# Attention loop of a fused transformer tower: longer software pipeline, 64-row score products, float32 values in column strips

### What is the reference?

```python
h = h + _L0_attn_ref(_layernorm(h, axis=-1), ...)
# in _L0_attn_ref: q, k, v come from two-stage projections of the normed rows; half of q and k is rotated
scores = jnp.einsum('bhqd,bhkd->bhqk', q, k) * scale
scores = jnp.where(causal[None, None], scores, -jnp.inf)
att = jax.nn.softmax(scores, axis=-1)
y = jnp.einsum('bhqk,bhkd->bhqd', att, v)
return y @ Wc
```

### What was edited?

- The front now works on `b + 2` (normed rows, `q` and `k` projections, rotation, split) and on `b + 1` (transposes of the split parts, `v`); the output projection works on `b - 2`.
- Both score products take 64 rows of the contraction for one head: the two heads of a pair of slots stand on rows 0 to 63 and 64 to 127 of `qT` and `kT`, and their products go to two different banks, alternating. `kT` before had two 128-row forms with zeros in one half. The number of 128-column products in `scores_for_max` rises from 8 of 256 to 16 of 128; in `scores_t` it stays at 16, each on 64 rows, as do those with `pick`.
- The mask product is gone from `scores_t`. GpSimd writes zeros over the masked probabilities after the exponential (`affine_select`, twice 128x1024 float32 in a step, in place). Two further rows of each slot carry a term that is large and negative where the key's block of 8 positions is later than the query's.
- The probabilities and `v` are float32 and not split. `v` is the stationary side: 16 products of 128 columns, each writing 32 partitions of `tail`, four strips of partitions in turn. The result stands transposed, so a copy (ACT) and four transposes (`back`) bring it back.
- The first norm is made by ACT instead of DVE, the copy of `kT` by ACT alone, the high parts of `q` by DVE instead of ACT.

The diff, cut to its core:

```diff
+            def pair_products(left, right, half):
+                for j in range(4):
+                    i = 4 * half + j
+                    for c, o in enumerate(parity_banks(half)):
+                        rows_of = slice(SLOT * c, SLOT * (c + 1))
+                        mm(o[:, j * P:(j + 1) * P], left[rows_of, i, :], right[rows_of, i, :],
+                           start=j == 0, stop=False, skip_group_check=True)
...
             def scores_t(b, p, half):
...
-                    x = mm(o.rearrange("q (h k) -> q h k", h=4), ident_bf[:, :],
-                           mask_kq[:, :].unsqueeze(1).to_broadcast([P, 4, P]), start=False, stop=True,
-                           skip_group_check=True)
+                pair_products(kT[p], qT[p], half)
+                for j in range(4):
+                    for c, o in enumerate(parity_banks(half)):
+                        rows_of = slice(SLOT * c, SLOT * (c + 1))
+                        x = mm(o[:, j * P:(j + 1) * P], pick[rows_of, 8 * half + 4 * c + j, :], mT[rows_of, :],
+                               start=False, stop=j == 3, skip_group_check=True)
...
-            def values(b, p, half):
-                pe.wait_ge(p_lo[half], at(b, 1))
...
-                    mm(o, ph[:, 0, h, :], vv[p][:, 0, h, :], start=True, stop=False)
-                    mm(o, ph[:, 0, h, :], vv[p][:, 1, h, :], start=False, stop=False)
-                    x = mm(o, ph[:, 1, h, :], vv[p][:, 0, h, :], start=False, stop=True)
+            def values(b, p):
+                for half in range(2):
+                    pe.wait_ge(masked[half], at(b, 1))
+                pe.wait_ge(v_saved, at(b, 1))
+                pe.wait_ge(ynT_saved, b)
+                for h in range(H):
+                    g, j = divmod(h, 4)
+                    x = mm(tail[32 * j:32 * j + 32, g * P:(g + 1) * P], vv[p][:, h, :], pT[:, place(h), :],
+                           start=True, stop=True, skip_group_check=True)
+                x.then_inc(pv_done, 1)
+            def back(b):
+                pe.wait_ge(yT_saved, at(b, 1))
...
+                for g in range(4):
+                    x = tr(front[:, g * P:(g + 1) * P], yT[:, g, :], ident[:, :])
...
TensorE's step:
+                scores_for_max(b, p, 0)
+                if next1: qk_t(at(b, 1))
+                scores_for_max(b, p, 1)
+                if last1: values(at(b, -1), 1 - p)
+                if last2: out_proj(at(b, -2))
+                if next2: xhat_t(at(b, 2))
+                if next1: v(at(b, 1), 1 - p)
+                max_t(b)
+                if last1: back(at(b, -1))
+                if next2: qk(at(b, 2), p)
+                scores_t(b, p, 0)
+                scores_t(b, p, 1)
+                if last1: yn_t(at(b, -1))
...
VectorE's step:
+                row_max(b, 0)
+                if next1: save_qT(at(b, 1), 1 - p)
+                row_max(b, 1)
+                split_max(b)
+                if next2: low_xT(at(b, 2), p)
+                if last2: add_attention(at(b, -2)); stats(at(b, -2), s_stats2)
+                if last1: divide(at(b, -1))
+                if next2: rope(at(b, 2)); split_qk(at(b, 2))
...
ScalarE's step:
+                if next2: norm1(at(b, 2))
+                if next1: save_kT(at(b, 1), 1 - p)
+                if next2: high_xT(at(b, 2), p)
+                if last1: save_yT(at(b, -1))
+                if next1: save_v(at(b, 1), 1 - p)
+                save_mT(b)
+                if next2: save_qk(at(b, 2))
+                exp(b, 0)
+                exp(b, 1)
+                if last1: save_ynT(at(b, -1))
...
GpSimd:
+            for b in range(NB):
+                for half in range(2):
+                    gp.wait_ge(exp_done[half], b + 1)
+                    p = pT[:, 8 * half:8 * half + 8, :]
+                    gp.affine_select(out=p, in_=p, pattern=[[0, 8], [1, P]], compare_op=ALU.is_ge, fill=0.0, base=0,
+                                     channel_multiplier=-1).then_inc(masked[half], 1)
```

More of the change, by code:

```diff
@@ L56, with place @@
 VSCALE = 64.0
-LIFT = 7.0
 WSCALE = 64.0
 MASKED = -1e30
+BLOCK, FAR = 8, 32768.0
+def place(h):
+    return h // 8 * 8 + h % 2 * 4 + h % 8 // 2
 def at(base, n):
@@ L122, in build @@
         xhat = sb("xhat", [P, C])
-        xT = sb("xT", [P, 2, CT, P], F16)
+        xT = [sb(f"xT{i}", [P, 2, CT, P], F16) for i in range(2)]
+        nmr = sb("nmr", [P, NB])
         qk = sb("qk", [P, 2 * H, DH])
@@ L130, in build @@
         qT = [sb(f"qT{i}", [P, HP, P], F16) for i in range(2)]
-        kT = [sb(f"kT{i}", [P, HP, 2, P], F16) for i in range(2)]
-        vv = [sb(f"vv{i}", [P, 2, H, DH + 1], F16) for i in range(2)]
+        kT = [sb(f"kT{i}", [P, HP, P], F16) for i in range(2)]
         negmax = sb("negmax", [P, H])
@@ L137, in build @@
         pT = sb("pT", [P, H, P])
-        ph = sb("ph", [P, 2, H, P], F16)
-        lift = sb("lift", [P, 1])
+        hot = sb("hot", [P, 2, NB, P], F16)
+        vv = [hot[:, i, 0:NB // 2].rearrange("p b q -> p (b q)").bitcast(F32).rearrange("p (h d) -> p h d", h=H)
+              for i in range(2)]
+        yT = sb("yT", [P, 4, P])
         rden = sb("rden", [P, H])
@@ L172, in build @@
         hot_hi = [sb(f"hot_hi{i}", [P, NB, ST], F16) for i in range(2)]
-        hot_lo = [ph[:, i] for i in range(2)]
+        hot_lo = [hot[:, i] for i in range(2)]
         token_of = sb("token_of", [P, E, ST], U32)
@@ L186, in build @@
         got = [sb(f"got{i}", [P, ST, ROW]) for i in range(2)]
-        gT = [kT[0][:, 4 * i:4 * i + 4, :, :].rearrange("p i j k -> p (i j k)").rearrange("p (k s) -> p k s", k=CT)
-              for i in range(2)]
+        gT = [kT[i][:, :, :].rearrange("p i k -> p (i k)").rearrange("p (k s) -> p k s", k=CT) for i in range(2)]
         tmp = qT[0][:, :, :].rearrange("p i k -> p (i k)").bitcast(F32).rearrange("p (i c) -> p i c", i=2)
@@ L369, in _ @@
                 ld(stage[:, 8 * j * C:8 * (j + 1) * C], a["wdT"][:, 8 * j * C:8 * (j + 1) * C], ld_down[j])
-            for dst, n in [(ident[:, :], "ident"), (raw[:, 0, :], "mask_qk"), (raw[:, 1, :], "mask_kq"),
-                           (raw[:, 2, :], "lower"),
+            for dst, n in [(ident[:, :], "ident"), (raw[:, 0, :], "mask_qk"), (raw[:, 1, :], "lower"),
+                           (flat(later_block[:, :, :]), "later_block"),
                            (flat(cos_t[:, :, :]), "cos"), (flat(sin_t[:, :, :]), "sin"),
@@ L452, in project, with qk, v @@
                         pe.wait_ge(xT_lo, at(b, 1))
-                    x = mm(o, xT[:, i, k, :], wqkv[:, j, k, cols], start=n == 0, stop=n == len(split_terms) - 1)
+                    x = mm(o, xT[p][:, i, k, :], wqkv[:, j, k, cols], start=n == 0, stop=n == len(split_terms) - 1)
                 return x
-            def qk(b):
+            def qk(b, p):
                 pe.wait_ge(xT_hi, at(b, 1))
[L458 to L464, removed]
+                pe.wait_ge(kT_saved, 2 * b)
+                pe.wait_ge(h2_ready, at(b, -3))
+                project(qk_ps[:, :], b, p, slice(0, 2 * C)).then_inc(qk_ready, 1)
+            def v(b, p):
+                pe.wait_ge(xT_hi, at(b, 1))
+                pe.wait_ge(v_saved, b)
+                project(v_ps[:, 0:C], b, p, slice(2 * C, 3 * C)).then_inc(v_ready, 1)
             def qk_t(b):
-                pe.wait_ge(parts_ready, at(b, 1))
-                pe.wait_ge(q_lo, at(b, 1))
+                pe.wait_ge(parts_ready, at(2 * b, 2))
+                pe.wait_ge(xT_lo, 2 if isinstance(b, int) and b == 0 else at(b, 1))
+                pe.wait_ge(qT_saved, 2 * b)
+                pe.wait_ge(yn_ready, at(b, -2))
                 split = flat(parts[:, :, :])
@@ L474, in qk_t, with parity_banks @@
                 x.then_inc(qkT_ready, 1)
+            def parity_banks(half):
+                return [ring[half][:, c * 512:(c + 1) * 512] for c in range(2)]
+            def pair_products(left, right, half):
[5 more added lines that the diff above has]
+                           start=j == 0, stop=False, skip_group_check=True)
             def scores_for_max(b, p, half):
                 pe.wait_ge(exp_done[half], b)
-                pe.wait_ge(kT_even_saved, at(2 * b, half + 1))
-                pe.wait_ge(kT_odd_saved, at(2 * b, half + 1))
+                pe.wait_ge(kT_saved, at(2 * b, half + 1))
                 pe.wait_ge(qT_saved, at(2 * b, half + 1))
[L481 to L486, removed]
+                pair_products(qT[p], kT[p], half)
+                for o in parity_banks(half):
                     x = mm(o.rearrange("q (h k) -> q h k", h=4), ident_bf[:, :],
@@ L493, in max_t @@
                 pe.wait_ge(mst_ready, at(b, 1))
+                pe.wait_ge(yT_saved, b)
                 tr(mT_ps, mst[:, :], ident_bf[:, :]).then_inc(mT_ready, 1)
             def scores_t(b, p, half):
-                if not half:
-                    pe.wait_ge(mT_saved, at(b, 1))
+                pe.wait_ge(mT_saved, at(b, 1))
                 pe.wait_ge(row_maxed[half], at(b, 1))
```

(205 more changed lines are left out.)

121 lines of the change are left out of this document (50 added, 71 removed).

### Where does the old version spend its time?

How to read it: one execution, slowest core, us unless ns; L and a number is a source line. 1 busy time by engine, 2 the same in 40 slices (tenths; PEclk the granted TensorE clock), 3 DMA queues, 4 the chain that set the end, 5 groups by cost and what they waited for, 6 DMA issues and landing times. The chain is left out here.

```text
span 500.8 us, 10738 instructions
## 1 busy us (share of the span) xinstructions
PE 400.7 (80%) x3946; PEld 284.1 (57%) x3946; DVE 366.7 (73%) x803; ACT 243.3 (49%) x395; POOL 211.9 (42%) x160
## 2 busy tenths in 40 slices
PE   1957899999999999966533205999999999998993
PEld 1744677766667776654422102666675758475762
DVE  0675889899988988886788873686776768666641
ACT  1642556665555566531410002948566574849450
POOL 3061333443443334432970053083838365563613
PEclk9998999999999999977555555999999999999997
DMA  8931000000000000000013026063728182736303
GB/s 204 331 107 63 2 12 12 11 10 20 12 10 10 10 10 10 12 12 22 1 51 123 1 39 215 1 152 103 205 52 232 32 242 26 226 62 192 43 2 41
DMA packets 24590, 36.65 MB, mean 73 GB/s; under 512 B 2961, under 2 KB 20626, under 8 KB 23954
## 3 DMA queue, kind: packets, MB, share of 16 engines
q1 hardware_dynamic: 18290, 26.96, 16.2%
q0 software_dynamic: 6144, 8.52, 9.5%
q10 hardware_dynamic: 128, 0.79, 0.8%
HBM read 27.81 MB, written 8.45 MB: 72 GB/s over the span
## 5 line engine op out<-in xcount | busy, mean ns | idle before, releaser
L348 POOL TENSOR_TENSOR ph<-pT,ph 128x1024 f16<-128x1024 f32 x31 | 66.0, 2127 | 118.9 <-ACT pT L1133 88.4
L1272 POOL DMA_INDIRECT out<-parts,token_of x32 | 70.9, 2216 | 82.6 <-DVE parts L1055 80.2
L650 PE MATMUL ring<-kT,wh 128*128 128x512 f16 x384 | 87.0, 385 | 1.4 <-DVE kT L1039 1.4
L1230 ACT ACTIVATE xwin<-ring,b1e 128x512 f16<-128x512 f32 x64 | 44.0, 687 | 58.9 <-PE ring L650 57.6
L1044 DVE TENSOR_TENSOR xwin<-pT,xwin 128x512 f16<-128x512 f32 x64 | 44.0, 691 | 38.1 <-ACT pT L1235 38.1
L650 PEld LDWEIGHTS ring<-kT,wh 128*128 128x128 f16 x384 | 37.5, 99 | 45.4 <-issue 2.5
L1265 POOL DMA_INDIRECT got<-token_rows,token_of x32 | 35.7, 1114 | 46.0 <-issue 45.3
L1235 ACT ACTIVATE pT<-ring,b1e 128x512 f32<-128x512 f32 x64 | 43.5, 680 | 0.0
L669 PE MATMUL ring<-wh,xwin 128*128 128x256 f16 x384 | 43.2, 273 | 0.0
L669 PEld LDWEIGHTS ring<-wh,xwin 128*128 128x128 f16 x384 | 37.5, 98 | 4.4
L781 DVE TENSOR_REDUCE negmax<-ring 128x8 f32<-128x1024 f32 x32 | 39.1, 1221 | 1.2 <-PE ring L487 1.0
(11 more groups left out here) (205 smaller groups left out, 941.2 us busy)
## 6 DMA issues: line engine op xcount, KB each, us to landing
stage<-in_w SPq DMA_DIRECT2D x16, 1024.0 KB, 6.7
stage<-in_wdT SPq DMA_DIRECT2D x3, 1024.0 KB, 12.4
token_rows<-rows SPq DMA_DIRECT2D x1, 2112.0 KB, 7.9
out<-resid SPq DMA_DIRECT2D x16, 128.0 KB, 1.7
b<-in_b SPq DMA_DIRECT2D x1, 1024.0 KB, 6.2
xwin<-in_xwin ACTq DMA_DIRECT2D x2, 384.0 KB, 7.8
got<-token_rows,token_of POOLq DMA_INDIRECT x32, 3.8
out<-parts,token_of POOLq DMA_INDIRECT x32, 4.6
```

The costliest lines, as they stand in the source:

```text
L348: e.tensor_tensor(ph[:, 1, h, :], pT[:, h, :], ph[:, 0, h, :], ALU.subtract).then_inc(p_lo[half], 1)
L650: x = mm(o, W1[p][i][:, k, f * P:(f + 1) * P], gT[j][:, k, :], start=n == 0, stop=n == len(split_terms) - 1)
L1230: sc.activation(hid[0][:, f, :], h1, ACT.Relu, bias=bias, scale=1.0 / WSCALE).then_inc(hid_hi, 1)
L1272: gp.indirect_dma_start(out_rows, bass.IndirectOffsetOnAxis(ap=token_of[:, e, t:t + 1], axis=0), contrib[:, t, :], None, compute_op=ALU.ad ...
```

### What were the times without the change?

| What | Before |
| --- | --- |
| timed runs, median (range) | 503.8 us (503.77 to 504.64) |
| the profiled execution, its own time | 502.65 us |
| span of the profile | 500.8 us |
| granted TensorE clock, mean | 0.906 |
| PE busy | 400.7 us (80%) |
| DVE busy | 366.7 us (73%) |
| ACT busy | 243.3 us (49%) |
| POOL busy | 211.9 us (42%) |

### Did it help?

The kernel now needs 9.0% more time.

The kernel after takes 550.1 us median (546.4 to 550.6), the kernel before beside it 504.6 us: a ratio of 1.090, 95% interval 1.087 to 1.092. It is slower by some 45 us, where about 16 us less were forecast (488 against 503.8). The profiled execution took 546.4 us, with a span of 544.2 us at a mean granted clock of 0.864.

A forecast was written before the change was run, and what follows sets the result against it. PE (148.8 of 160 us busy) and DVE (142.1) were both taken to bind. A step falling from 11.1 to 10.0 us saves 1.1 us times 16, about 17 us, with 1 us given back: 488 us, range 473 to 505.

The forecast's parts named there:

- a new wait: In the loop, values need both `affine_select`s of the step before, 2.1 us each; a step of 10 to 10.5 us.
- the case that GpSimd needs only half for a pass: In the loop, if GpSimd needs half of 2.1 us for one input, DVE binds at about 9.6 us.
- the cast of `q`: In DVE's share of the step, work gained by the change, priced at 0.42 us.
- The sum: DVE's operations lost and gained in a step: about 2.0 us less, from roughly 11.1 to 9.2 us.
- The second mask product: On PE in the loop, dropping it saves 1.5 us a step by busy time.
- VectorE's sum binds: In the loop, DVE's work sets the step at about 9.6 us if GpSimd needs half the assumed time.
- The prologue: Before the loop, longer; with the epilogue it gives back 1 us of the gain.
- The strongest way to the slow side: PE's column strips don't overlap; values take 4.5 us behind GpSimd's wait, step 12.5, kernel about 526 us; slower overall: 0.17.
- 64-row products in pairs: On PE in the loop, paired 64-row products should save a further microsecond if they overlap.

### Why was the prediction wrong?

**The main cause.** The forecast was 488 us, 473 to 505, with a step of 10.0 us; the kernel takes 550 us and a step 14.0. GpSimd's `affine_select` passes over the probabilities, twice 128x1024 float32 a step, run exactly while VectorE splits `q` and `k`, and the casts of the split end only after the pass that they meet: two casts took 1.20 and 1.30 us where the same shape took 0.42. These casts lie on the serial loop of the step. With `affine_select` removed and the mask added by a product again, everything else of the change kept, the kernel took 502.2 us; with the pass narrowed to one head of eight (the zeros of the others left out), 502.8 us.

**How 1.7 us became 3.** TensorE's wait for the split is 2.3 to 2.6 us, against 0.7 to 1.0 with the narrow pass, and behind it the granted clock is at 0.50 for 3 to 3.5 us in most steps read and for over 5 us in one. Kept busy there with 18 products that nobody reads, TensorE held clock 1.00 and the kernel took 526.8 us, with the casts as slow as before. Its step took 12.5 us. So of the 3.0 us a step between 14.0 and 11.0, half is the delay itself and half the clock that the delay brought down.

**The step that failed: what GpSimd's pass delays.** The prediction saw a new wait in it, but the wrong one: values that wait for both passes, at 2.1 us each, the second ending 3.2 us after the last exponential. Measured, a pass takes 1.2 us, the second ends 1.5 us after the exponentials (127.9 to 129.4 us in the step shown), and the values start only at 134.0 us: they never wait for it. What it delays is VectorE's split, at the opposite end of the step. The prediction also had the case that GpSimd needs only half for a pass, and gave it a step of 9.6 us: the pass did take about half, and the step 14.0. It took the cast of `q` at 0.42 us, as if nothing ran beside it, and put what a pass does to VectorE at nothing. The trace of before had the sign, on tile negmax:

```profile
L789 DVE CAST mst<-negmax x16: 175/680/1005, 50.4 to 215.5; 128x16 bf16<-128x16 f32 x16
```

A cast of 16 columns with a median of 680 ns and a minimum of 175: in the step read there, GpSimd worked from 125.66 to 127.78 us, and the cast from 127.14 to 127.82. In the kernel after the same cast takes 175 ns, since GpSimd is then idle, and those of the split pay instead.

**The work saved did not shorten the step.** The sum took 2.0 us a step from VectorE, and that was nearly right: with the pass narrowed its busy share of the loop fell from 89% to 74%, from 9.9 to 8.2 us a step, and TensorE's from 94% to 84%, from 10.5 to 9.3 us (windows from 60 to 200 us). The second mask product was priced at 1.5 us a step; with it put back TensorE is busy 10.2 us a step instead of 9.3, so it is worth 0.9. But the step of the kernel with the narrow pass takes 11.0 us, against 11.1 before. The claim that VectorE's sum binds, at about 9.6 us a step, fails: what binds is the loop from the projection over the split back to the projection. In the kernel after, TensorE comes from the transposes of the parts to the end of the next projection in 8.6 us (116.7 to 125.3), and from there to the next transposes, over copy, rotation and split, it takes 5.3 us (to 130.7): together the step of 13.9. With the narrow pass the parts are 7.3 and 3.8 us, together 11.1. The new order puts the transposes of the parts at the start of TensorE's step and the projection near its end, behind values, output projection, `v` and the back transposes. Only the transposed scores, two small transposes and half of the next scores are left to cover rotation and split, 2.9 us (125.3 to 128.2). In the step before the change TensorE had `v`, half of the values and the longer score products between the two, 4.8 us (126.9 to 131.7), and no wait ahead of these transposes. Either stretch holds one other wait of 0.5 us. With the projection moved ahead of the values as well, and the pass narrow, a step took 10.6 us and the kernel 497.9 us: some of the forecast gain is there, once the two obstacles are reduced.

**The prologue** was put at 1 us together with the epilogue and took 5.2 us: the pipeline, two sequences deep, rotates and splits the second sequence before the first row maximum, which moved from 47.4 to 52.6 us. This also hides a gain: with the mask product put back, the row maxima span 160.0 us against 166.8 before, but the first stands at 53.0 us, and the kernel ends level, at 502.2 us.

**What was right.** The strongest way to the slow side was that the column strips might not overlap, with 526 us. They do: 2048 float32 columns took 1.08 us at full clock (1.1 forecast). 64-row products in pairs overlap too: eight took 0.40 us, where eight of 128 columns on all 128 rows, the transposes of the parts, took 0.62. TensorE's new forms are not the cause of the loss: the kernel with the mask product put back has them all.

### What carries over to other kernels?

When work moves to GpSimd, look up which VectorE instructions will run at that moment and whether they read and write SBUF only; if those are on the critical loop, work on an idle GpSimd is not free, while a mask product on TensorE that stands in a wait costs nothing that shows here. A deeper software pipeline shortens a step only if, along each engine's in-order list, producer and consumer are moved apart; follow the loop once around before dividing busy time by steps. And a delay ahead of TensorE cost nearly double here (3.0 us a step for 1.7 us of slower casts): price the slower clock that follows it, not only the wait.

### What did the hardware show that was not expected?

- These VectorE casts and subtractions, whose operands all lie in SBUF, ended just after the GpSimd pass that they met: 128x512 casts 1.20 and 1.30 instead of 0.42 us, float32 subtractions of 256 columns 1.32 and 1.30 instead of 0.42, each about 0.28 us after the pass, and a 16-column cast 0.68 instead of 0.175, 0.03 us after it. The row maximum, which reads PSUM, was not touched: 1.22 us at 125.83 us in the kernel before, inside GpSimd's 125.66 to 127.78. The Trainium skill, page "SBUF — State Buffer", section "SBUF: two separate sides", describes this: GpSimd shares one pair of ports with VectorE operations in a 2-port mode, and with those that have two SBUF inputs when GpSimd's own operation reads SBUF, as all passes here do; whichever starts first has the pair under an exclusive lock for its whole instruction. The traces agree on both kinds of operation. That the slow casts are in such a mode isn't shown by a profile; their lengths are.
- The traces fit a lock that works the other way too. With the narrow pass (128x128), GpSimd's first instruction of a step took 0.29 to 0.35 us, and the second, which starts just behind or together with a subtraction of VectorE, 0.48 to 0.57 (60 to 160 us). In the tile view of that kernel on pT, 60 to 205 us:

```profile
L1303 POOL TENSOR_SCALAR_AFFINE_SELECT pT<-pT x28: 292/416/567, 60.2 to 204.4; 128x128 f32<-128x128 f32 x28
```

- The granted clock of the loop was 0.88 (60 to 200 us) with a wait of 2.3 to 2.6 us in each step read, 0.94 with waits of 1.5 to 1.8 us, and 0.99 with waits of 0.7 to 1.0 us. Adding 1.9 us of work a step made the kernel 23 us faster.
